# Decoder megakernel on 8 cores: another order of work in the passes of a selective scan

### What is the reference?

```python
for each of 4 blocks:                      # h = layer_norm(residual)
    x, z = split(h @ in_w.T)               # 256 channels each
    x = silu(conv1d_causal(x, 4 taps) + cb)
    x_dbl = x @ xp_w.T                     # 64 for dt, 16 for B, 16 for C
    dt = softplus(x_dbl[..., :64] @ dtp_w.T + dtp_b)
    A = -exp(A_log)                        # 256 channels x 16 states
    def step(hstate, inp):
        dA = jnp.exp(dt_i[..., None] * A)
        hstate = dA * hstate + (dt_i * x_i)[..., None] * B_i[:, None, :]
        y = jnp.einsum('bdn,bn->bd', hstate, C_i)
    y = ys + Dp * x
    residual += (y * silu(z)) @ out_w.T
```

### What does the change do?

It alters the four order tables, who makes which input (pair 4 goes to VectorE and pair 6 to GpSimd), the number of input buffers (4 to 6), and how two PSUM sums are begun. The sums' bank is started by a product with a zero tile (`none`, bf16, 128 x 512), and the direct products come right behind it, ahead of sum 0. In `project` one product of 256 columns brings in the residual, ahead of the wait for the join.

```diff
--- before.py
+++ after.py
@@ -1053,7 +1053,7 @@
 UNITS = DS
 LANES_RUN = PAIR * NCH
 RUN = LANES_RUN * CH
-INPUTS = 4
+INPUTS = 6
 READS = 6
 
 SUM, TURNS, DECAY, WIDE, NARROW = 0, 1, 3, 6, 7
@@ -1064,7 +1064,7 @@
 VECTOR_LAST = (6, 7)
 
 
-POOL_MADE = (2, 4, 5, 7)
+POOL_MADE = (2, 5, 6, 7)
 VECTOR_MADE = tuple(p for p in range(PAIRS) if p not in POOL_MADE)
 
 
@@ -1073,22 +1073,23 @@
 GROUPS = DS // GROUP
 
 TENSOR_ORDER = (
-    ("last sums", 14), ("last sums", 15), ("project", 0), ("sums", 0), ("sums", 1), ("direct", 0), ("turn", 0),
-    ("conv", 0), ("conv", 1), ("gate", 0), ("rank", 0), ("sums", 2), ("sums", 3), ("dt", 0), ("sums", 4), ("sums", 5),
-    ("sums", 6), ("sums", 7), ("sums", 8), ("sums", 9), ("sums", 10), ("sums", 11), ("sums", 12), ("sums", 13))
+    ("last sums", 14), ("last sums", 15), ("project", 0), ("direct", 0), ("sums", 0), ("sums", 1), ("turn", 0), ("conv", 0), ("conv", 1),
+    ("gate", 0), ("sums", 2), ("sums", 3), ("rank", 0), ("dt", 0), ("sums", 4), ("sums", 5), ("sums", 6), ("sums", 7),
+    ("sums", 8), ("sums", 9), ("sums", 10), ("sums", 11), ("sums", 12), ("sums", 13))
 SCALAR_ORDER = (
-    ("decay", 0), ("decay", 1), ("keep", 0), ("decay", 2), ("decay", 3), ("decay", 4), ("add", 0), ("root", 0),
-    ("decay", 5), ("norm", 0), ("turn", 0), ("decay", 6), ("decay", 7), ("decay", 8), ("decay", 9), ("decay", 10),
-    ("x", 0), ("z", 0), ("tables", 0), ("decay", 11), ("rank", 0), ("decay", 12), ("decay", 13), ("mag", 0),
-    ("decay", 14), ("relu", 0), ("over", 0), ("decay", 15), ("small", 0), ("square", 0), ("under", 0), ("big", 0),
+    ("decay", 0), ("decay", 1), ("keep", 0), ("decay", 2), ("decay", 3), ("add", 0), ("decay", 4),
+    ("root", 0), ("decay", 5), ("norm", 0), ("turn", 0), ("decay", 6), ("decay", 7), ("decay", 8), ("x", 0), ("z", 0),
+    ("tables", 0), ("decay", 9), ("rank", 0), ("decay", 10), ("decay", 11), ("mag", 0), ("decay", 12), ("relu", 0),
+    ("over", 0), ("decay", 13), ("small", 0), ("square", 0), ("decay", 14), ("under", 0), ("decay", 15), ("big", 0),
     ("log", 0))
 VECTOR_ORDER = (
-    ("input", 0), ("scan", 0), ("scan", 1), ("join", 0), ("input", 1), ("input", 3), ("scan", 2), ("stats", 0),
-    ("scan", 3), ("root", 0), ("scan", 4), ("scan", 5), ("input", 6), ("scan", 6), ("scan", 7), ("scan", 8), ("scan", 9), ("scan", 10), ("scan", 11), ("scan", 12), ("scan", 13), ("scan", 14), ("scan", 15),
-    ("soft", 0), ("soft", 1), ("soft", 2), ("soft", 3), ("u", 0))
+    ("input", 0), ("scan", 0), ("join", 0), ("scan", 1), ("input", 1), ("stats", 0), ("scan", 2), ("root", 0),
+    ("scan", 3), ("scan", 4), ("scan", 5), ("input", 3), ("input", 4), ("scan", 6),
+    ("scan", 7), ("scan", 8), ("scan", 9), ("scan", 10), ("scan", 11), ("scan", 12), 
+    ("scan", 13), ("scan", 14), ("scan", 15), ("soft", 0), ("soft", 1), ("soft", 2), ("soft", 3), ("u", 0))
 POOL_ORDER = (
-    ("input", 2), ("read", 0), ("input", 4), ("input", 5), ("read", 1), ("read", 2), ("read", 3), ("read", 4),
-    ("input", 7), ("read", 5), ("read", 6), ("read", 7))
+    ("input", 2), ("read", 0), ("input", 5), ("input", 6), ("read", 1), ("read", 2), ("input", 7), ("read", 3), ("read", 4),
+    ("read", 5), ("read", 6), ("read", 7))
 
 
 class Early:
@@ -1307,6 +1308,7 @@
 
         self.xn, self.h_t = sb("xn", [P, CT, D]), sb("h_t", [P, PAD + S])
         self.rank = sb("rank", [DR + 1, CH])
+        self.none = chip.sb(ctx, "m_none", [P, S], BF16)
         self.mag, self.over, self.big, self.series = (sb(n, [P, NCH, CH]) for n in ("mag", "over", "big", "series"))
 
         self.state = sb("state", [P, PAIRS, RUN])
@@ -1385,7 +1387,7 @@
 
     def __init__(self, chip, m, ctx):
         self.chip, self.m = chip, m
-        names = ("one", "stats", "moments", "log", "rough", "newton", "rooted", "shift", "normed", "turned", "h", "conv", "gate", "x_silu",
+        names = ("one", "none", "stats", "moments", "log", "rough", "newton", "rooted", "shift", "normed", "turned", "h", "conv", "gate", "x_silu",
                  "z_silu", "ranked", "rank_out", "bc_out", "dt_raw", "dt_out", "abs", "over", "small", "squared", "under", "big", "logged", "soft", "dt", "u")
         self.f = {n: chip.sem("mf_" + n) for n in names}
         names = ("written", "kept", "decay", "input_v", "input_g", "half", "state", "read", "read_v", "summed", "gated", "projected",
@@ -1440,6 +1442,8 @@
             @block.gpsimd
             def _(g):
                 g.memset(self.m.rank[DR:DR + 1, :], 1.0).then_inc(self.f["one"], 1)
+                g.wait_ge(self.f["one"], 1)
+                g.memset(self.m.none[:], 0.0).then_inc(self.f["none"], 1)
                 for core, front, ended in self.stages():
                     for what, n in POOL_ORDER:
                         if core is not None:
@@ -1503,17 +1507,19 @@
                 pe.wait_ge(s["read_v"], own)
             else:
                 pe.wait_ge(s["read"], q + 1)
-        if n == 0 and k >= 1:
-
-            pe.wait_ge(s["gated"], k)
         done = pe.matmul(self.chip.bank[:, SUM, :], self.chip.ident[:],
                          m.read[:, q % READS, n % PAIR].rearrange("p c t -> p (c t)"),
-                         start=(n == 0), stop=(n == UNITS - 1))
+                         start=False, stop=(n == UNITS - 1))
         if n % PAIR == PAIR - 1:
             done.then_inc(s["summed"], 1)
 
     def add_direct(self, pe, k):
 
+        if k == 0:
+            pe.wait_ge(self.f["none"], 1)
+        else:
+            pe.wait_ge(self.s["gated"], k)
+        pe.matmul(self.chip.bank[:, SUM, :], self.m.none[:, 0:P], self.m.none[:], start=True, stop=False)
         for c in range(NCH):
             pe.matmul(self.half(SUM, c), self.m.w.direct[:, k // CHUNKS, c], self.m.xs[:, c, self.cols(k)],
                       start=False, stop=False)
@@ -1645,16 +1651,17 @@
 
     def project(self, pe, k):
         m, s = self.m, self.s
+        pe.wait_ge(self.f["bc_out"], min(k + 2, PASSES))
+        if k >= 1:
+            pe.wait_ge(s["added"], k)
+        pe.matmul(self.half(NARROW, 1), self.chip.ident[:], self.residual(k).rearrange("p t d -> p (t d)"),
+                  start=True, stop=False)
         pe.wait_ge(s["gated"], k + 1)
-
-        pe.wait_ge(self.f["bc_out"], min(k + 2, PASSES))
         for t in range(CT):
             at = k % CHUNKS * CH + t * P
-            pe.matmul(self.half(NARROW, 1)[:, t * D:(t + 1) * D], self.chip.ident[:], self.residual(k)[:, t, :],
-                      start=True, stop=False)
             for c in range(NCH):
                 last = pe.matmul(self.half(NARROW, 1)[:, t * D:(t + 1) * D], m.xs[:, c, at:at + P],
-                                 m.w.out_w[:, k // CHUNKS, c, :], start=False, stop=(c == NCH - 1))
+                                 m.w.out_w[:, k // CHUNKS, c, :], start=False, stop=(t == CT - 1 and c == NCH - 1))
         last.then_inc(s["projected"], 1)
 
     def residual(self, k):
```

### Where does the old version spend its time?

The page is one execution under the profiler, slowest core; times in us unless marked ns, Lnnn a source line. Parts: engine busy times, 40 slices in busy tenths (PEclk is TensorE's granted clock), DMA queues, the critical chain, the costliest instruction groups (busy, mean ns, idle before and its releaser), DMA issues. The chain is left out here.

```text
span 597.1 us, 6707 instructions; the slowest of 8 cores (588.6 to 597.1 us)
## 1 busy us (share of the span) xinstructions
PE 366.5 (61%) x1568; PEld 212.6 (36%) x1568; DVE 461.5 (77%) x1161; ACT 302.3 (51%) x679; POOL 275.9 (46%) x166
## 2 busy tenths in 40 slices
PE   7399895986945287786977687786867220000323
PEld 3156553573433154434453354444332110000111
DVE  5489983696651969899798979899896589998555
ACT  2488882341345486776859496876852320000022
POOL 3403601600510697869799697969795200001000
PEclk9599995796977598899989797899988755555555
DMA  4893000000001707071521707080610000000000
GB/s 111 222 269 107 4 3 1 0 2 0 0 2 29 255 3 281 1 241 45 164 120 25 260 8 276 1 281 3 227 58 1 1 11 1 9 10 4 0 1 9
DMA packets 24588, 45.41 MB, mean 76 GB/s; under 512 B 8039, under 2 KB 14308, under 8 KB 24420
## 3 DMA queue, kind: packets, MB, share of 16 engines
q1 hardware_dynamic: 22724, 43.84, 23.3%
q10 hardware_dynamic: 1824, 1.14, 0.8%
HBM read 42.49 MB, written 0.39 MB: 72 GB/s over the span
## 5 line engine op out<-in xcount | busy, mean ns | idle before, releaser
L1624 POOL TENSOR_TENSOR m_read<-m_state,m_c_rep 128x1024 f32<-128x1024 f32 x62 | 145.2, 2354 | 10.1 <-DVE bank L1605 3.5
L1509 PE MATMUL bank<-m_read,ident 128*128 128x512 f32 x256 | 128.2, 651 | 26.7 <-POOL m_read L1624 26.7
L1542 ACT ACTIVATE bank<-bank,w_a 128x256 f32<-128x256 f32 (+1 forms) x256 | 101.7, 453 | 30.9 <-DVE bank L1844 13.5
L1567 POOL TENSOR_TENSOR m_inp<-m_u_kept,m_b_rep 128x1024 f32<-128x1024 f32 x32 | 75.1, 2348 | 53.5 <-ACT m_u_kept L1528 48.4
L1594 DVE TENSOR_TENSOR_SCAN m_state<-bank,m_state,m_inp 128x256 f32<-128x256 f32 x128 | 85.0, 729 | 7.4 <-ACT bank L1542 6.6
L1585 DVE TENSOR_TENSOR_SCAN m_state<-bank,m_inp 128x512 f32<-128x512 f32 x64 | 74.6, 1206 | 16.8 <-ACT bank L1542 15.9
L1509 PEld LDWEIGHTS bank<-m_read,ident 128*128 128x128 f32 x256 | 52.3, 209 | 87.2 <-issue 52.5
L539 ACT ACTIVATE s_prob<-bank,s_least 128x512 f32<-128x512 f32 x64 | 43.6, 688 | 8.9 <-DVE s_least L466 5.8
L2224 PE MATMUL bank<-db_follow,db_below 77*77 77x512 f16 x2 | 1.3, 633 | 72.2 <-DVE db_follow L2167 70.1
L466 DVE TENSOR_REDUCE s_least<-bank 128x1 f32<-128x512 f32 x64 | 41.2, 679 | 3.1 <-PE bank L414 3.1
L1567 DVE TENSOR_TENSOR m_inp<-bank,m_b_rep 128x1024 f32<-128x1024 f32 x32 | 38.3, 1218 | 2.6 <-DMA m_b_rep<-m_rows 1.3
(11 more groups left out here) (391 smaller groups left out, 745.0 us busy)
## 6 DMA issues: line engine op xcount, KB each, us to landing
m_b_rep<-m_rows SPq DMA_DIRECT2D x32, 512.0 KB, 7.4
m_c_rep<-m_rows SPq DMA_DIRECT2D x32, 512.0 KB, 9.2
w_taps<-in_mb_conv SPq DMA_DIRECT2D x1, 2048.0 KB
w_in_w<-in_mb_in SPq DMA_DIRECT2D x1, 1024.0 KB
s_k<-kparts SPq DMA_DIRECT2D x6, 128.0 KB, 2.5
w_out_w<-in_mb_out SPq DMA_DIRECT2D x1, 512.0 KB
s_q<-qparts SPq DMA_DIRECT2D x3, 128.0 KB, 2.3
s_q<-qparts ACTq DMA_DIRECT2D x3, 128.0 KB, 3.6
```

The source lines that it names most:

```text
L1509: done = pe.matmul(self.chip.bank[:, SUM, :], self.chip.ident[:], m.read[:, q % READS, n % PAIR].rearrange("p c t -> p (c t)"), start=(n = ...
L1542: last = a.activation(self.half(DECAY + at % DECAYS, c)[:, first:], step_of(m, k)[:, c, first:], ACT.Exp, scale=m.w.a[:, k // CHUNKS, c, n ...
L1567: return eng.tensor_tensor(lanes(m.inp[:, q % INPUTS]), u.unsqueeze(1).broadcast_to([P, PAIR, NCH, CH]), over_channels(m.b_rep, p), ALU.mult)
L1624: return eng.tensor_tensor(m.read[:, q % READS], lanes(m.state[:, p]), over_channels(m.c_rep, p), ALU.mult)
```

### How long did it take before?

| | before |
|---|---|
| median of 3 runs | 599.92 us (597.83 to 604.87) |
| the profiled execution | 598.93 us, span 597.1 us |
| spans of the cores | 588.6 to 597.1 us |
| mean granted clock of TensorE | 0.80 of full (0.792 to 0.808) |
| VectorE busy | 461.5 us, 77% of the span |
| TensorE busy (products) | 366.5 us, 61% |
| ScalarE busy | 302.3 us, 51% |
| GpSimd busy | 275.9 us, 46% |
| joins (the gate times the sums, once a pass) | from 234.1 to 462.7 us |

### What did the forecast say?

VectorE, nearly always busy, was taken to wait for ScalarE's decays, with 16.3 us as the ceiling. Three passes at 1.7 us and four at 0.4 us sum to 6.7 us, giving 593.2 us, between 586 and 600.

### Faster or slower?

The edit saved 1.5% of the run time.

The kernel after takes 589.89 us (median of 4 runs, 588.90 to 590.63); the kernel before, timed beside it, 602.39 us (4 runs, 597.83 to 608.80). The ratio is 0.9849, 95% interval 0.9828 to 0.9871: 1.5% faster. The profiled execution of after has a span of 587.4 us on its slowest core (579.3 to 587.4 us over the cores) and a mean granted clock of 0.814 to 0.828.

A forecast was written before the change was run, and what follows sets the result against it.

The forecast's parts named there:

- the main mechanism: Scan passes: Silus start two decays earlier, covered by two vector inputs and scans 6 to 8, removing waits of 2.46 and 1.95 us.
- The term of pass 0: First pass: no separate forecast; counted among the four even passes, each expected to gain 0.4 us.
- In an even pass the two cancel ...; I keep 0.4 us of gain.: Even passes: reload ending 3.8 us earlier at best offsets about 3.7 us more ScalarE work behind the Silus; 0.4 us gained.
- The wait named for the reload: ScalarE: z's Silu still waits for gate products, these for the second vector input, so the reload ends 3.8 us earlier at best.
- In an odd pass 1.7 of 2.3 us.: Odd passes: longer scans let ScalarE keep ahead more easily, so 1.7 of 2.3 us is gained in each of three.
- The direct products ahead of the sums take them out of the way of the turn; the zero product is small.: TensorE: direct products no longer delay the transposition of the normalized rows; the added zero product costs little; no time given.
- the way in which this could fail: ScalarE waits at the Silu, its longer tail ending a microsecond later per pass: 607 us; slower by over 1% had 0.11.
- Joining one scan earlier saves nothing by itself.: VectorE's join: moving it one scan earlier gains nothing alone, since the statistics may then wait some tenths for the projection.
- The wait of the statistics for the projection: After the earlier join: the statistics may wait some tenths of a us for the projection.
- GpSimd ... gets close to its bound but keeps a little slack.: GpSimd: at 12 operations a pass it nears its bound but keeps a little slack.

### Why was the prediction right, and where its steps missed?

The prediction was 593.2 us, between 586 and 600, from 599.92 us, with 0.52 for a gain of over 1%. Measured were 589.89 us and a gain of 1.5% (1.3 to 1.7%). The number and the main mechanism came out. The term of pass 0 had the wrong sign and the last pass was left out; that the misses cancel is luck.

**The main cause.** Before, VectorE waited up to 2.46 us a pass behind the two Silus and their table loads. The change makes ScalarE reach the first decay behind them earlier than its work behind them grew, but only because three things move together: ScalarE's order, TensorE's order, and VectorE's with GpSimd's. With any one of them put back the gain is gone: ScalarE put back 600.63 us (1.0032 of before, which took 598.66 us beside these runs), TensorE put back 599.64 us (1.0013), VectorE and GpSimd put back 606.00 us (1.0115). ScalarE's new order alone costs 1.0% (605.10 us). Not taken apart are the number of input buffers and, on TensorE's side, the places of the direct products, the rank and the residual.

The mechanism is a sum that closes. The loop has eight passes; the even ones scan 512 elements at a time, the odd ones twice 256. A pass runs from one product u of VectorE to the next. Times are us from the start of an even pass on the slowest core (pass 6 of before, pass 4 otherwise; pass 6 in the rows "sums at full clock" and "slow convolution"):

```
                                      convolution  first decay behind  pass   from that
                                      begins       the table reload    ends   decay to end
before                                12.83        21.51               31.95  10.44
after                                 10.73        17.36               31.06  13.70
ScalarE put back                      11.90        22.43               33.15  10.72
TensorE put back                      13.48        20.01               33.71  13.70
the same, sums at full clock          11.29        17.83               31.53  13.70
VectorE and GpSimd put back           12.82        19.35               33.04  13.69
the same, slow convolution            12.82        21.03               34.72  13.69
ScalarE's order alone                 12.82        19.36               33.05  13.69
```

With the new order on ScalarE an even pass ends 13.7 us after that decay, in all these kernels and on all cores (14.2 us on four cores of one execution, at a granted clock of 0.81). That is 3.26 us more than in pass 6 of before (some passes of its other cores had up to 11.1 us, and would need less), so the decay has to come 3.26 us earlier for a draw. It came 4.15 us earlier in after, but only 1.5 us with TensorE put back and 2.16 us with VectorE and GpSimd put back.

The new order also ties ScalarE to the convolution. In even passes the decay now comes 6.5 to 6.6 us after a convolution at full clock begins, and a convolution of 5.41 in place of 3.72 us delays it by 1.68 us. Before, the convolution was through 1.3 to 3.0 us ahead of the Silu: in 10 odd passes of before it took 5.41 us, and the decay stayed at 22.86 us. So the granted clock of TensorE now counts.

With TensorE put back the two sums ahead of the turn took longer than 1.98 us in 33 of the 48 passes 1 to 6 of the eight cores (3.78 us at a granted clock of 0.50 in pass 4), and those passes took 33.5 to 34.3 us. In after it was 10 of 48, and only three of them were longer for it, by 0.9 us. Where the sums ran at full clock that kernel would still have gained, 31.53 us in place of 31.95 us.

With VectorE and GpSimd put back the convolution begins 2.1 us later than in after even at full clock, which alone loses the gain, and in 16 of 48 passes it was slow besides. With ScalarE put back the convolution comes 0.9 us earlier than before and nothing is made of it: the decay comes 0.9 us later than before, and the join, moved one scan earlier, waits 0.85 us for its sums.

**"In an even pass the two cancel ...; I keep 0.4 us of gain."** Right in mechanism: the prediction had 3.7 us of longer work and a reload ending 3.8 us earlier; measured were 3.26 and 4.15 us, so 0.89 us. The three even passes with a front behind the first gained 0.47, 2.44 and 0.88 us. The wait named for the reload, that of z's Silu for the gate products and theirs for VectorE's second input, is there in the odd passes (0.47 and 0.37 us in pass 5); in the even passes ScalarE waited 0.35 us for the convolution instead.

**In an odd pass 1.7 of 2.3 us.** Right: 1.79, 1.24 and 1.80 us. The first decay behind the reload came 4.5 us earlier, and the time from it to the end of the pass grew by 2.7 to 3.2 us.

**The term of pass 0 was wrong in sign.** Pass 0 was counted as an even pass like the others with +0.4 us; on the slowest core it lost 2.26 us. TensorE had idled 15.3 us there, and ran the first two sums at half clock (3.78 us), as it had before. Before, the direct products stood between the sums and the turn and the clock was full again when the convolution began (3.72 us); now the convolution began at half clock and took 5.67 us, and ScalarE, two decays earlier at the Silu, waited for it. With TensorE kept busy ahead of these sums, by 18 products with a tile of zeros, the pass took 33.29 us in place of 37.23 us. The slow convolution is not the whole loss: on cores 3, 5 and 7 it took 3.72 us and the pass 32.6 us, where the shortest pass 0 of before, on cores 3 and 4, took 31.7 us. On core 3 the first decay behind the reload came 2.3 us earlier and the work behind it had grown by 3.2 us. The Trainium skill says, in "TensorE: Matmul & The Clock Gate", under "What's actually happening", that the throttled clock is the default and that activity releases it; the trace agrees, with 0.50 in the sums behind the idle time and 1.00 in the same sums behind the 18 products.

**The last pass was left out of the sum.** It gained 1.94 us. Input 7 no longer stands ahead of GpSimd's last read, so TensorE does not idle 2.62 us ahead of its last sums; the last 12 products of the sums took 5.44 us in place of 7.11 us. Before and after:

```profile
455.56 7.11 PE L1509 MATMUL bank<-m_read,ident 128*128 128x512 f32 x12 [2.62 <-POOL m_read L1624]
448.03 5.44 PE L1510 MATMUL bank<-m_read,ident 128*128 128x512 f32 x12 [0.33 <-POOL m_read L1630]
```

The granted clock was 0.76 in these sums before and 1.00 after. With TensorE put back the pass stayed at 31.8 us on all cores; with VectorE's and GpSimd's orders put back it took 33.3 us on five cores and 31.60 us on three, so their side brings most of the gain, by way of the clock. ScalarE's order has a share too: with it put back the pass took 33.14 us, 1.26 us of it the join's wait for its sums.

**"The direct products ahead of the sums take them out of the way of the turn; the zero product is small."** Given no time, but TensorE's side, of which this is one part, is worth the whole gain. With all of it put back the kernel is 1.7% slower than after (1.0013 to 0.9849), for the most part because the half clock then falls on the sums ahead of the turn. The direct products alone were not tried. The prediction also named the way in which this could fail, ScalarE waiting at the Silu with the longer tail behind it. That is what the kernels do that have the new order on ScalarE without one of the other parts: their pass 4 is 2.0 to 2.7 us longer than that of after.

**"Joining one scan earlier saves nothing by itself."** It was not run alone, so it stays open. The wait of the statistics for the projection occurred once, with 0.34 us. With ScalarE's order put back the early join waited for the sums in six passes more than in after, 5.6 us in all.

**"GpSimd ... gets close to its bound but keeps a little slack."** Right: it was busy 27.8 of 31.0 us in pass 6.

The total came out right because misses cancel. The passes gained 8.3 us where the sum had 6.7 us: 2.7 us less in pass 0, 1.9 us more in the last pass, 2.6 us more in passes 2, 4 and 6 (1.5 us of it the two waits in pass 4 of before), 0.3 us less in the odd passes. The rest of the 9.7 us between the spans lies outside the passes.

### What carries over to other kernels?

In a loop whose engines are mixed by fixed orders, moving one engine's block earlier pays only as far as its inputs also come earlier: work out both the time at which the block can begin and the work that now stands behind it, and compare the two. Take the first and the last turn of the loop as cases of their own, since idle engines, the clock and the missing neighbours make them differ from the middle. When parts of a change are undone one by one and each undoing costs the whole gain, the parts are not additive, and none of them should be credited or dropped alone. Before a loss is put down to an order, list how long the same products took in every pass and on every core: here the same two sums took 1.98 or 3.78 us, and that decided more than the order itself.

### What did the runs show of the hardware?

The time between TensorE's return from idle and the full clock is not the same on all cores of one execution. On core 6 of after the sums of pass 0 began at 203.79 us, behind 15.3 us of idle time, and the convolution, 4.9 us later, still took 5.67 us; on core 3 they began at 197.06 us, behind 12.7 us, and the convolution, 4.8 us later, took 3.72 us. Pass 0 was 37.23 us on the one and 32.59 us on the other, so the slowest core of a launch is in part chosen by this; 2.6 us of the difference lie ahead of the sums. In the same way, with the orders of VectorE and GpSimd put back, two convolutions of one core, both behind the same products and a gap of 1.05 to 1.08 us, took 3.72 and 5.41 us. They differ in where the clock had been low: the two sums ahead of the gap had a granted clock of 1.00 in the one case and 0.64 in the other.

The table loads take 1.28 us each, and the next operation starts with them over: in pass 4 of the kernel before with ScalarE's new order alone the reload began at 350.01 us and the decay at 351.31 us. The Trainium skill has 1283 ns for the load and about 1380 ns more for a drain, in "ScalarE: Activation LUTs", under "What ACT_TABLE_LOAD costs"; the trace agrees with the first, and no such second part shows here between z's Silu (349.39 us, 0.60 us long) and that decay, so here the measured 1.28 us counts.
